# Mixture-of-experts layer: where the x rows of the early token tiles are added to their output rows

**Trace summary.** One profiled execution on the slowest core, in us unless ns is written; L12 is line 12 of the kernel. 1 busy time (PEld: TensorE's weight loads), 2 busy tenths in 40 slices (PEclk: granted clock), 3 DMA queues, 4 the chain that ended last, 5 costly groups with the idle time before them and its releaser, 6 DMA issues.

```text
span 604.6 us, 9649 instructions
## 1 busy us (share of the span) xinstructions
PE 579.0 (96%) x2594; PEld 288.7 (48%) x2594; DVE 413.2 (68%) x899; ACT 322.0 (53%) x607; POOL 194.4 (32%) x259
## 2 busy tenths in 40 slices
PE   5999999899799999999999998999999999999997
PEld 0224646746344444444444343444445556564646
DVE  2588579888577766667667665766526969695755
ACT  2647986556577776766666665766532222222220
POOL 0000000022433222333433433542108858585500
PEclk9999999699899999999999999999999999999999
DMA  8959797473999999999999999999648796969441
GB/s 280 402 181 370 251 312 244 139 246 120 182 203 287 272 252 219 271 245 276 236 261 231 223 262 219 279 229 249 168 162 274 213 342 199 342 192 329 135 145 70
DMA packets 175681, 143.76 MB, mean 238 GB/s; under 512 B 119888, under 2 KB 136272, under 8 KB 175632
## 3 DMA queue, kind: packets, MB, share of 16 engines
q1 hardware_dynamic: 164832, 107.75, 66.9%
q0 software_dynamic: 10800, 35.40, 21.1%
HBM read 88.19 MB, written 27.00 MB: 191 GB/s over the span
## 4 chain that ended last, share of the span: by engine, by line
PE 59%; SPq 13%; DVE 9%; DMA 8%; ACT 6%; issue 4%; POOL 0%; DVEq 0%; POOLq 0%; ACTq 0%
PE bank L1160 21%; PE bank L1224 15%; PE bank L1177 11%; PE bank L1238 8%; SPq L400 5%; DMA area<-gs_t 4%; SPq L405 4%; PE bank L1139 2%; ACT wexp L594 2%; DMA wexp<-in_xT 2%; SPq L393 2%; PE bank L1190 1%; DMA htx<-xrow 1%; SPq L340 1%; DVE gs_t L967 1%
## 5 line engine op out<-in xcount | busy, mean ns | idle before, releaser
L1238 PE MATMUL bank<-wexp,area 128*128 x426 | 103.3, 379 | 4.9 <-DMA area<-gs_t 4.8
L1160 PE MATMUL bank<-htx,swgu 128*128 128x512 f16 x480 | 104.6, 379 | 0.0
L1224 PE MATMUL bank<-wexp,htx 128*128 x420 | 97.9, 384 | 3.1 <-DMA htx<-xrow 2.1
L1224 PE MATMUL bank<-wexp,xb 128*128 x432 | 99.1, 379 | 1.3 <-DMA xb<-xb 1.0
L514 POOL DMA_INDIRECT area<-in_x,idx_e x71 | 71.2, 1003 | 11.3 <-POOL idx_e L510 9.2
L1160 PEld LDWEIGHTS bank<-htx,swgu 128*128 128x128 f16 x480 | 46.6, 98 | 56.8 <-issue 1.0
L553 POOL DMA_INDIRECT wexp<-slot_rows,idx_c x64 | 68.1, 1065 | 15.3 <-issue 10.8
L1238 PEld LDWEIGHTS bank<-wexp,area 128*128 128x128 f16 x426 | 41.2, 98 | 56.4 <-issue 7.6
L1224 PEld LDWEIGHTS bank<-wexp,htx 128*128 128x128 f16 x420 | 41.2, 99 | 54.9 <-issue 7.5
L1224 PEld LDWEIGHTS bank<-wexp,xb 128*128 128x128 f16 x432 | 41.7, 98 | 53.7 <-issue 4.1
L1049 DVE SCALAR_TENSOR_TENSOR gs_t<-htx,h_scale,gs_t 128x256 f16<-128x256 f32 x71 | 34.4, 485 | 46.4 <-ACT gs_t L711 44.8
(11 more groups left out here) (158 smaller groups left out, 724.2 us busy)
## 6 DMA issues: line engine op xcount, KB each, us to landing
slot_rows<-area SPq DMA_DIRECT2D x71, 256.0 KB, 4.3
htx<-in_xT SPq DMA_DIRECT2D x6, 1024.0 KB, 8.9
area<-in_x SPq DMA_DIRECT2D x20, 256.0 KB, 5.9
out_dram<-area SPq DMA_DIRECT2D x20, 256.0 KB, 4.6
wexp<-in_w_gate SPq DMA_DIRECT2D x9, 512.0 KB, 4.3
wexp<-in_w_up SPq DMA_DIRECT2D x9, 512.0 KB, 5.3
area<-in_w_down SPq DMA_DIRECT2D x9, 512.0 KB, 5.2
wexp<-in_xT SPq DMA_DIRECT2D x4, 1024.0 KB, 13.7
```

The source lines that it names most:

```text
L1160: last = mm(ps[b][:, :], swgu[:, which, wp, k, m * P:(m + 1) * P], xhl[:, xp, k, :], start=n == 0, stop=n == 3 * KH - 1)
L1224: last = mm(ps_gu[b][:, :], xts[b][:, xp * KH + k, :], w, start=n == 0, stop=n == 3 * KH - 1)
L1238: last = mm(ps_y[b][:, :], hts[:, b, hp * KM + m, :], w, start=n == 0, stop=n == 3 * KM - 1)
```

**Timings so far.**

- time, median of 3 runs: 610.94 us (608.3 to 611.68)
- the profiled execution: 606.38 us, span 604.6 us
- PE busy: 579.0 us (96%)
- DVE busy: 413.2 us (68%)
- ACT busy: 322.0 us (53%)
- POOL busy: 194.4 us (32%)
- share of the chain that ended last, PE at L1160, L1224, L1177, L1238: 21%, 15%, 11%, 8%

**Reference program.**

```python
scores = softmax(logits); topk_w, topk_idx = top_k(scores, 2)      # weights normed to 1
gp = leaky(einsum('th,ehm->etm', x, w_gate)); up = einsum('th,ehm->etm', x, w_up)
y_all = einsum('etm,emh->eth', gp * up, w_down)
y = (y_all[topk_idx, arange(T)] * topk_w[..., None]).sum(1)        # two experts for each token
p = leaky(hidden @ sw_gate) * (hidden @ sw_up) @ sw_down           # shared part
return x + y + p
```

**Patch.** The x rows of the early groups are no longer loaded through `x_piece` beside the expert tiles. Each wide late group loads four of them with one DMA into a buffer of its own (`x_old`, in the space of expert weights no longer needed), right after the group's own x rows and before the transposed x of the next group. GpSimd adds them one at a time behind the fourth to seventh gather of that group. VectorE waited once for all twelve additions; it now waits for each of them before it combines that early tile.

```diff
-        LAST_AT, LOAD_STEP, SPLIT_LAG, ADD_LAG = 1, 3, 2, 8
+        LAST_AT, LOAD_STEP, SPLIT_LAG = 1, 3, 2
...
+        x_old = [wexp[:, 4096 + YB * TOPK * H + n * TPG * H:4096 + YB * TOPK * H + (n + 1) * TPG * H]
+                 .rearrange("p (t h) -> p t h", t=TPG) for n in range(EARLY)]
...
-            def load_row(t):
-                if t:
-                    sp.wait_ge(x_added, t)
-                else:
-                    sp.wait_ge(xlo_ok, EARLY * KH + KH)
-                    sp.wait_ge(p_ok, EARLY * TPG)
-                sp.dma_start(x_piece, x[t * P:(t + 1) * P, :]).then_inc(xr_in, 16)
...
-                    if i in range(ROWS_AT, ROWS_AT + LOAD_STEP * EARLY * TPG, LOAD_STEP):
-                        load_row((i - ROWS_AT) // LOAD_STEP)
...
                     sp.dma_start(z[:, t, :], x[bass.ds((g * TPG + t) * P, P), :]).then_inc(z_in[t], 16)
+                if first_old is not None:
+                    sp.dma_start(x_old[first_old // TPG], x[first_old * P:(first_old + TPG) * P, :].rearrange("(t p) h -> p t h", p=P)
+                                 ).then_inc(xr_in, 16)
                 if not last:
                     sp.wait_ge(xhi_ok, g * KH + KH)
                     sp.wait_ge(xlo_ok, g * KH + KH)
-                    if first:
-                        sp.wait_ge(x_added, EARLY * TPG)
                     sp.dma_start(xa_late, xT_v[:, :, bass.ds(g * GT + GT, GT)]).then_inc(xa_in, 16)
...
             def add_x(t):
-                pool.wait_ge(xr_in, 16 * (t + 1))
-                nc.gpsimd.tensor_tensor(acc[:, t, :], acc[:, t, :], x_piece, ALU.add).then_inc(x_added, 1)
+                pool.wait_ge(xr_in, 16 * (t // TPG + 1))
+                nc.gpsimd.tensor_tensor(acc[:, t, :], acc[:, t, :], x_old[t // TPG][:, t % TPG, :], ALU.add).then_inc(x_added, 1)
...
                 turn_x(i, i % U)
-                if i in range(ROWS_AT + ADD_LAG, TILES - 1, LOAD_STEP):
-                    add_x((i - ROWS_AT - ADD_LAG) // LOAD_STEP)
...
                 for n in range(YW):
                     turn_y((g - EARLY) * YW + n, n, tiles[n + 1])
+                    if n in range(YB - 1, YB - 1 + TPG):
+                        add_x((g - EARLY) * TPG + n - (YB - 1))
...
                         else:
+                            dve.wait_ge(x_added, first_old + t + 1)
                             row = acc[:, bass.ds(first_old + t, 1), :].rearrange("p o h -> p (o h)")
                             combine(row, first_old + t, q, n % YB, turns)
...
-            dve.wait_ge(x_added, EARLY * TPG)
             late(EARLY, 0, first_old=0)
```

More of the change, by code:

```diff
@@ L544, in _ @@
             gather_x(TILES - 1)
-            for t in range(len(range(ROWS_AT + ADD_LAG, TILES - 1, LOAD_STEP)), EARLY * TPG):
-                add_x(t)
             def index_y(c, b):
```

**Predicted.** The prediction took TensorE to bound both places, with VectorE close behind it in the late groups. Its terms summed as 611 - 5 + 10 + 18 + 5 = 639 us, lowered to 634 for overlap; range 615 to 648.

**After the run.** New time over old: 1.041, so slower.

The changed kernel took 632.45 us (median of ten runs, 627.96 to 636.1) where the kernel before took 606.7 us beside it (603.49 to 611.87). The ratio is 1.041, with a 95% interval of 1.036 to 1.046. The profiled execution took 633.90 us, with a span of 632.1 us.

What follows compares the result with a forecast made beforehand.

Steps and rivals of the forecast that it cites:

- The gain in the expert tiles: Expert tiles with row loads: taking rows and additions out gives back TensorE's 5.0 us of idle time and no more.
- No slack on VectorE: Late groups: TensorE takes 31.6 us a group, one VectorE cycle 31.5 us, so VectorE's slack is about a microsecond or two.
- The first wide group: First late group: GpSimd's start-up moves along, its addition ends near 472, VectorE stands 11 us, about 10 reach TensorE.
- The late landing of the rows: Next two groups: rows land near 498, the addition ends near 499, VectorE wanted the tile at 492.7: 6.5 us late.
- The 3 us a group put down to later gathers: Next two groups: four additions of 1.4 us and the later gathers follow GpSimd's wait, some 3 us more a group.
- The 5 us for the first light group: First light group, after the wide ones: about 5 us of loss left for it.
- The sum of the terms: Late groups: 10 us for the first, 18 for the next two at 9 each, 5 for the first light group.
- The 5 us taken off at the end for overlap: Whole kernel: some of the summed losses will overlap, so the forecast goes from 639 to 634 us.

**Why the prediction was right, and where it was not.**

The forecast was slower, 634 us; the kernel took 632.45 us. The main cause is that the change puts GpSimd's additions into the late groups (the last five groups of token tiles), where VectorE follows so closely behind TensorE that nearly every microsecond of its delay reaches the end: VectorE waited 20.8 us for additions, its own instructions ran 9.9 us longer beside them, and the late groups took 31.3 us longer. With only the additions and the waits for them left out of the changed kernel, its late groups took 157.5 us in place of 187.9; before the change they took 156.6.

- **The gain in the expert tiles.** The prediction took 5.0 us, the idle time of TensorE in the stretch with row loads. After the change that stretch is busy 120.00 of 120 us, and the late groups begin 3.8 us earlier. Over the traces of the six kernels without row loads beside the expert tiles the late groups begin between 441.3 and 446.3 us, 443.7 in the mean, and in the one trace of the kernel before at 448.0: 4.3 us of gain, with a scatter about as large. The step held in kind; its size, and whether it was no more than 5 us, stays open. An estimate from the medians, the difference of the times less the difference of the late groups, gives 5.5 us for the changed kernel (25.7 longer, with late groups 31.3 longer) and 11.8 us for the kernel without additions, which ran on another chip (10.9 shorter, with late groups 0.9 longer).
- **No slack on VectorE.** The prediction read a cycle of 31.5 us of VectorE beside 31.6 us a group of TensorE. It held: VectorE's cycle grew to 40.4 us (507.88 to 548.28 at the same instruction), and the second and third wide groups to 40.6 and 41.1 us.
- **The first wide group, predicted at 10 us.** It cost 12.9 us. The step said that GpSimd's start-up of 7.8 us ahead of its first addition moves along and that VectorE would stand 11 us; it came as 7.4 us and 8.7 us. An addition of one column placed earlier, where GpSimd has nothing to do, took the start-up out: VectorE's wait fell from 8.7 to 1.4 us, this group from 39.4 to 33.1 us, and the late groups together by 8.3 us. Most of the rest of the 12.9 us is in VectorE's stretched instructions (3.3 us in this group), which this term did not have.
- **The late landing of the rows, predicted at 6.5 us a group on VectorE.** VectorE stood 5.6 and 6.5 us. The rows took 9.1 us to land, in the median, and were issued only behind the group's own x rows. Issued one group earlier they took both waits away and 10.9 us off the late groups.
- **The 3 us a group put down to later gathers: right size, wrong mechanism.** The prediction said that four additions of 1.4 us would push GpSimd's gathers back until VectorE waited for them. VectorE waited 3.7 us for gathered rows in the late groups, once, at the very start, where it had waited 2.9 us before. What cost the 3 us was that additions held up VectorE's own instructions: in the second wide group one went from 0.69 to 1.99 us, another from 0.69 to 1.19 and four together from 2.73 to 4.16 us, 3.2 us in all. Over the late groups it was 9.9 us in the changed kernel and 12.4 us with both the start-up and the wait for rows taken out. That kernel's late groups still took 13.5 us more than without additions, and VectorE's waits for additions were only 2.2 us of that. With each addition cut to a quarter of its columns the stretching fell to 2.2 us and the late groups by 8.4 us; of the 5 us that remained the cause was not tried.
- **The 5 us for the first light group: wrong.** That group took 31.6 us, as before. The step carried a lag of VectorE over that later gathers would have built up, and there were none. In the sum this error offset what the first wide group was short of.

The sum of the terms, 33 us for the late groups, stands beside 31.3 us. It came so near by two errors that cancelled in part, the light group (5 for 0) against the first wide group (10 for 12.9). The 5 us taken off at the end for overlap have nothing in the runs behind them: the three wide groups lost 12.9, 9.0 and 9.4 us one after the other. That the forecast still met the time within 2 us is luck as well: it started from 611 us, where the ten runs of the kernel before gave 606.7, and these 4.3 us made up for the 5 taken off. It said 23 us slower, and the measured change was 25.7.

The stretching is what the Trainium skill leads one to expect: its page "SBUF — State Buffer", section "Who interferes with whom", says that a VectorE instruction with two inputs in SBUF takes its second input through the read interface that it shares with GpSimd, that this shared pair of ports is an exclusive lock, and that the order of issue decides who blocks. This case's trace agrees on the first two: the three kinds of instruction that grew have two SBUF inputs, and the one at 474.93 us grew by 1.29 us beside an addition of 1.29 us. The order can't be read from the trace: VectorE's record there starts 0.13 us before the addition's, and VectorE was the one held up.

TensorE shows the same loss in its own account. It was idle 20.5 us ahead of its down matmuls for VectorE's `ht_late`, and the 240 of them took 67.1 us in place of 56.3, and the granted clock in the two stretches of 40 us from 475 us on was 0.93 and no longer 1.00. After the longest idle time, 6.8 us before 472.2 us, the granted clock from 471 to 474 us was 0.50, the lower of its two levels (1.2 GHz in place of 2.4), and single matmuls took up to 796 ns where the median is 389. The groups of the page, first of the kernel before and then of the kernel after, with the busy time and the mean ns of one, and the idle time ahead:

```profile
L1177 PE MATMUL bank<-swd,ht_late 128*128 128x512 f32 x240 | 56.3, 394 | 0.0
```

```profile
L1169 PE MATMUL bank<-swd,ht_late 128*128 128x512 f32 x240 | 67.1, 441 | 20.5 <-DVE ht_late L963 20.5
```

20.5 and 10.8 us make 31.3. The lower clock need not be a third cause beside VectorE's 30.7 us (20.8 of waits and 9.9 of stretching): VectorE's account is nearly full without it, so at full clock TensorE would, by this argument, have stood idle for most of that time. No run separates the two.

**What to carry to other kernels.**

Work moved off a stage where it costs little has to be priced in the stage that receives it, by the slack of the engine that will wait there: twelve row loads and additions cost some 4 us by the traces beside the expert tiles (up to 12 by the medians) and 31 us beside late groups in which VectorE had about none; 16.9 us of these went by issuing the rows earlier and starting GpSimd's additions before the late groups. A load that an in-order engine will wait for should be issued a whole stage ahead, and the first instruction of a new kind on GpSimd belongs where GpSimd stands idle. An addition on GpSimd between two SBUF tiles can take up to its own length from VectorE too, when VectorE runs an instruction with two SBUF inputs at the same time: twelve additions of 1.29 us made VectorE's instructions 12.4 us longer.

**What the runs showed of the hardware.**

- The first elementwise addition on GpSimd has 7.4 to 8.5 us ahead of it in every kernel that has one, whatever its width (7.9, 7.8 and 8.5 us ahead of one column), and those after it wait at most for their rows. In the trace it begins with two pool configuration instructions right behind the last gather (at 286.9 us before, 458.6 us after). The Trainium skill's "GPSIMD Engine Reference", section "2.1 Instruction dispatch", puts the first call of freshly loaded code on GpSimd at about 6 us more. If it is that load which stands here, the runs say more.
- GpSimd's addition of 128 x 512 numbers took 1.29 us in the late groups, and of 128 x 128 numbers 0.46 us at the least. VectorE's instruction on two SBUF tiles grew by up to the full length of the addition, although by the records it had started up to 0.3 us before it (474.93 against 475.06, 479.05 against 479.37). It is not always VectorE that stands: with the additions cut to 128 columns one took 0.97 us in place of 0.46, while VectorE's instruction on two SBUF tiles beside it kept its 0.69 us (493.98 and 493.95 us).
